# Two graph attention layers on one core: the rows of three layer norms stay in PSUM for VectorE, three buffers for x, and another order on every engine

## The chip, the cores and the metric

The kernel runs on one core of one Trainium2 chip. The time is the device time of one execution in microseconds (us); lower is better.

## What is computed

128 graphs of 128 nodes with 256 features each (fp32) go through two attention layers. With 8 heads of 32 features, layer 0 is, for each graph:

```python
q, k = heads(x @ Wq + bq), heads(x @ Wk + bk)
attn = softmax(q @ k.T / sqrt(32))
out  = sum over r in 0..3 of (attn * (adj == r)) @ heads(x @ Wv[r] + bv[r])
x1   = ln(x + out @ Wo + bo) * g1 + beta1
x2   = ln(x1 + gelu(x1 @ W1 + b1) @ W2 + b2) * g2 + beta2
```

and layer 1 is

```python
e    = leaky(q1 @ k1.T), masked where adj <= 0, with q1, k1, v1 from x2 without biases
o1   = ln(softmax(e) @ v1) * g1' + b1'
out  = ln(concat(o1, x2) @ Wffn.T) * g2' + b2' + x2
```

`ln` subtracts the mean of a row and multiplies with `1 / sqrt(variance + 1e-5)`.

## The kernel before, in words

The unit of work is a pair of graphs (G = 2), so there are 64 pairs. A pair is 256 rows; a tile of rows is [128 nodes, 2 graphs, 256 features], a transposed one [128 features, 2 chunks, 256 nodes]. Most products are made of fp16 parts: a value is cut into a high part (ScalarE, a copy to fp16) and a low part (the rest, a subtraction on VectorE or GpSimd), and three matmuls stand for one. So nearly every tile goes through a transpose on TensorE into PSUM, a "high" on ScalarE, a "low" on VectorE, and back to TensorE.

A pair goes through these stages (names as in the code; the tile in PSUM is named for its job): x is loaded (`load_x`) and transposed (`xT0`); `q0`, `k0`; scores `s0_0` to `s0_3` and their softmax (maximum on VectorE, `exp_0` on ScalarE, the cut into high and low); a DMA transposes the probabilities; `by_edge_type` on VectorE multiplies them with the masks of the four edge types, `edges`; values `v0_0` to `v0_3`; attention `o0_0`, `o0_1`; its transpose `oT0`; output projection `y0`; residual and layer norm to `x1`; its transpose `yT0`; hidden layer `h_0` to `h_3` with gelu; `f`; residual and layer norm to `x2`; its transpose `xT1`; `q1`, `k1`, `v1`, scores `s1_0` to `s1_3`, softmax, DMA transpose, attention `o1_0`, `o1_1`; layer norm of `o1`; its transpose `oT1`; last product `w`; layer norm of `w`, plus x2; store.

Each engine has its program written out by hand: `steps(n)` on that engine lists which stage of which pair it does in step n, and the pairs overlap (`live(n - 5)` is work on pair n - 5). Engines run their lists strictly in order; every handover is a semaphore. The table `PE_BANKS` gives for each job on TensorE, in the order of TensorE's list, its bank of the eight of PSUM, its lag in steps, and the semaphore that says that the bank has been read; before a job TensorE waits until the job that had this bank before is done with (`bank_free`). So the order on TensorE, the banks and the order on the other engines depend on each other. SP issues all loads, stores and DMA transposes in the order of its own list, also each behind its waits.

A layer norm before the change has these steps. VectorE adds the residual (`residual_0` L1049, `residual_ff` L1060) and writes the rows to SBUF; it makes the statistics (L1023) and aggregates them (L1033); GpSimd adds eps and raises to -1/2 (`rstd`, L1202 and L1204); VectorE normalizes in SBUF (`normalize`, L1040); GpSimd multiplies with the gain and adds the shift (`x1_scaled` L1221, `x1_shifted` L1225, `x2_scaled` L1243, `x2_shifted` L1248). For `w` GpSimd also makes -mean * rstd (L1213, L1215), ScalarE normalizes (`last_rows_normed`, L837), and GpSimd multiplies with the gain (L1268) and adds to x2 + b2' (L1273). The layer norm of `o1` has no gain and shift at this place (they are in ScalarE's step behind the transpose, L847).

Of the kernel before, what the change touches and what calls it, by code (L numbers as in the profile page):

```python
# [14 lines left out]
G = 2  # L15
# [10 lines left out]
CONSTANTS = 10  # L26
DEPTH = 8
# [3 lines left out]
    ("q1", 6, 7, "q1_sb", 1, 1),  # L31
    ("yT0", 2, 6, "yT0_lo", 1, 1),
    ("edges", 5, 5, "p0_masked", 4, 4),
    ("k1", 1, 7, "k1_sb", 1, 1),
    ("h_0", 4, 6, "h_gelu", 4, 1),
    ("h_1", 2, 6, "h_gelu", 4, 2),
    ("h_2", 3, 6, "h_gelu", 4, 3),
    ("s1_0", 1, 7, "s1_leaky", 4, 1),
    ("s1_1", 7, 7, "s1_leaky", 4, 2),
    ("s1_2", 0, 7, "s1_leaky", 4, 3),  # L40
    ("s1_3", 6, 7, "s1_leaky", 4, 4),
    ("h_3", 4, 6, "h_gelu", 4, 4),
    ("o1_0", 2, 8, "o1_scaled", 2, 1),
    ("o1_1", 3, 8, "o1_scaled", 2, 2),
    ("o0_0", 1, 5, "o0_added", 2, 1),
    ("s0_0", 0, 4, "p0_lo", 4, 1),
    ("s0_1", 4, 4, "p0_lo", 4, 2),
    ("s0_2", 6, 4, "p0_lo", 4, 3),
    ("s0_3", 2, 4, "p0_lo", 4, 4),
    ("xT0", 7, 3, "xT0_lo", 1, 1),  # L50
    ("o0_1", 3, 5, "o0_added", 2, 2),
    ("f", 5, 6, "f_added", 1, 1),
    ("v0_0", 3, 4, "v0_lo", 4, 1),
    ("v0_1", 1, 4, "v0_lo", 4, 2),
    ("oT0", 0, 5, "oT0_lo", 1, 1),
    ("oT1", 4, 8, "oT1_affine", 1, 1),
    ("v0_2", 5, 4, "v0_lo", 4, 3),
    ("v0_3", 0, 4, "v0_lo", 4, 4),
    ("y0", 4, 5, "y0_added", 1, 1),
    ("w", 3, 8, "w_normed", 1, 1),  # L60
    ("xT1", 6, 6, "xT1_lo", 1, 1),
    ("v1", 4, 7, "v1_lo", 1, 1),
    ("q0", 2, 3, "q0_sb", 1, 1),
    ("k0", 7, 3, "k0_sb", 1, 1),
# [16 lines left out]
            "q1_sb", "k1_sb", "v1_hi", "s1_leaky", "p1_exp", "p1_hi", "oT1_hi", "w_normed",  # L81
# [3 lines left out]
    "dve": ["v0_lo", "p0_max", "p0_lo", "p0_masked", "o0_recip", "o0_added", "y0_added", "y0_stats", "y0_mean", "y0_normed",  # L85
            "f_added", "f_stats", "f_mean", "f_normed", "v1_lo", "adj1_mask", "p1_max", "o1_recip", "o1_scaled", "o1_stats",
            "o1_mean", "o1_normed", "w_stats", "w_mean",
# [16 lines left out]
def build(nc, a, out):  # L104
# [12 lines left out]
    with ExitStack() as ctx:  # L117
# [44 lines left out]
        y0 = sb("y0", [G, D])  # L162
# [4 lines left out]
        f = sb("f", [G, D])  # L167
# [8 lines left out]
        w_n = sb("w_n", [G, D])  # L176
        w_shift = sb("w_shift", [G])
# [46 lines left out]
        with nc.Block() as block:  # L224
# [38 lines left out]
            def _(pool):  # L263
# [10 lines left out]
                nc.gpsimd.memset(minus_one[:], -1.0).then_inc(s_const, 1)  # L274
# [89 lines left out]
        def landed(m):  # L364

            return 16 * (m // 2) + 16
# [20 lines left out]
        with nc.Block() as block:  # L387

            @block.sync
            def _(sp):  # L390
                def load_x(m):
                    u = m % 2
                    if past(m - 1):
                        sp.wait_ge(S["xT0_ps"], m - 1)
                        sp.wait_ge(S["x_plus_bo"], m - 1)
                    sp.dma_start(x_sb[u][:], x_d[bass.ds(m * G, G)].rearrange("g t d -> t g d")).then_inc(S[f"x_in_{u}"], 16)
# [33 lines left out]
                def steps(n):  # L430
                    if live(n - 2):
                        transpose_probs_0(n - 2, 0)
                        transpose_probs_0(n - 2, 1)
                    if live(n - 1):
                        load_adj0(n - 1)
                    if live(n - 5):
                        transpose_probs_1(n - 5, 0)
                        transpose_probs_1(n - 5, 1)
                    if live(n):
                        load_x(n)  # L440
                    if live(n - 3):
                        load_adj1(n - 3)
                    if live(n - 6):
                        store(n - 6)
# [5 lines left out]
            def _(pe):  # L450
# [34 lines left out]
                def transpose_x(m):  # L485
                    u = m % 2
                    bank_free("xT0", m)
                    pe.wait_ge(S[f"x_in_{u}"], landed(m))
# [158 lines left out]
                def steps(n):  # L647
                    if live(n - 7):
                        queries_keys_1(n - 7, "q1", wq1)
                    if live(n - 6):  # L650
                        transpose_x1(n - 6)
                    if live(n - 5):
                        transpose_edges(n - 5)
                    if live(n - 7):
                        queries_keys_1(n - 7, "k1", wk1)
                    if live(n - 6):
                        hidden(n - 6, 0)
                        hidden(n - 6, 1)
# [686 lines left out]
```

## Time and profile before

| | |
|---|---|
| median of 3 runs | 2527.88 us (2527.27 to 2528.18) |
| the profiled execution, its own time | 2530.18 us |
| its span, first to last instruction | 2528.3 us |
| mean granted TensorE clock | 0.991 |
| busy: TensorE, VectorE, ScalarE, GpSimd | 96%, 84%, 88%, 76% |

The profiled execution is one execution; 1.9 us of its time lie outside the span, and it took 2.30 us more than the median of the runs. The busy shares are means over the whole span; a page of the profile also has the span in 40 slices, the groups of instructions, and a line of time for each engine. Two instructions of an engine can overlap in the line of time by a little, so the distance from start to start is what an instruction costs its engine, and is shorter than its own duration.

### The profile page before, as it was taken

The page shows a single profiled execution, that of the slowest core. Times are in us where ns is not written, and L with a number is a line of the kernel's source. Part 1 is how long each engine was busy: PE and PEld are TensorE (multiplying, and loading weights), DVE is VectorE, ACT ScalarE, POOL GpSimd, SP SyncE. Part 2 cuts the span into 40 slices and gives each one's busy share as a digit, 9 for nine tenths or more (in the row PEclk, how much of TensorE's full clock was granted, in tenths as well). Part 3 has the DMA queues.
Part 4 walks back from the last instruction along what each step waited for, and adds up shares of the span by engine and source line. Part 5 has one row for each costly group of instructions (what it writes and reads, how often), then busy time and mean ns, then how long its engine had stood idle before and what let it go on. Part 6 is the DMA issues. An engine that isn't in the chain of part 4 may idle for free. (4 is left out here: it accounts for less than half of the span.)

```text
span 2528.3 us, 83141 instructions
## 1 busy us (share of the span) xinstructions
PE 2430.5 (96%) x31496; PEld 1984.4 (78%) x31496; DVE 2122.6 (84%) x3730; ACT 2212.6 (88%) x6224; POOL 1925.9 (76%) x2126
## 2 busy tenths in 40 slices
PE   3899999999999999999999999999999999999984
PEld 2678888888888888888888888878888888888873
DVE  3788888888889888889888888888888888888863
ACT  4699999989989989989989989989989989999973
POOL 1477787787788778778778778778778778778774
PEclk9999999999999999999999999999999999999997
DMA  5234433533433433443442442442443443443332
GB/s 135 58 55 83 93 61 80 93 67 75 93 71 71 93 75 67 93 78 63 94 82 59 94 83 59 93 87 59 88 92 57 85 94 60 81 93 61 77 64 47
DMA packets 610636, 196.75 MB, mean 78 GB/s; under 512 B 539328, under 2 KB 609472, under 8 KB 610240
## 3 DMA queue, kind: packets, MB, share of 16 engines
q1 hardware_dynamic: 607072, 188.02, 38.5%
q8 instruction: 253, 4.15, 0.7%
q10 hardware_dynamic: 3168, 3.41, 0.5%
q14 instruction: 143, 1.17, 0.1%
HBM read 40.38 MB, written 16.78 MB: 23 GB/s over the span
## 5 line engine op out<-in xcount | busy, mean ns | idle before, releaser
L982 DVE TENSOR_TENSOR pm<-pT,bank 128x4096 f16<-128x4096 f16 x256 | 567.6, 2279 | 0.0
L459 PE MATMUL bank<-wv,xT 128*128 128x512 f16 (+1 forms) x2304 | 456.6, 344 | 0.0
L1172 POOL TENSOR_TENSOR h<-h_f,h 128x512 f16<-128x512 f32 x256 | 297.3, 1174 | 117.5 <-ACT h L730 117.5
L459 PE MATMUL bank<-yT,w 128*128 128x256 f16 x3072 | 356.8, 273 | 1.2 <-DVE yT L944 1.2
L754 ACT ACTIVATE bank<-bank,p_nmax 128x128 f32<-128x128 f32 x1024 | 353.9, 364 | 4.4 <-DVE p_nmax L968 4.3
L459 PE MATMUL bank<-w,h 128*128 128x256 f16 x3072 | 347.3, 273 | 2.8 <-POOL h L1172 2.8
L459 PEld LDWEIGHTS bank<-wv,xT 128*128 128x128 f16 x2304 | 225.2, 98 | 148.3 <-issue 0.5
L743 ACT ACTIVATE p<-p,p_nmax 128x128 f32<-128x128 f32 x1024 | 336.0, 437 | 1.3 <-DVE p_nmax L961 0.6
L459 PEld LDWEIGHTS bank<-yT,w 128*128 128x128 f16 x3072 | 295.1, 98 | 42.8 <-issue 1.6
L459 PEld LDWEIGHTS bank<-w,h 128*128 128x128 f16 x3072 | 296.5, 98 | 37.4 <-issue 2.9
L1172 POOL TENSOR_TENSOR p1h<-p,p1h 128x512 f16<-128x512 f32 x256 | 296.6, 1159 | 30.5 <-ACT p1h L784 30.4
L563 PE MATMUL bank<-v,pm 128*128 128x64 f16 (+1 forms) x8192 | 243.2, 184 | 4.7 <-issue 4.7
L563 PEld LDWEIGHTS bank<-v,pm 128*128 128x128 f16 x8192 | 235.7, 96 | 5.8 <-issue 4.8
L754 ACT ACTIVATION_READ_ACCUMULATOR bank<-bank,p_nmax 128x1 f32 x1024 | 238.1, 232 | 0.0
L1180 POOL TENSOR_SCALAR edge_rows<-adj_i 128x256 f16<-128x256 int32 x256 | 213.4, 851 | 25.1 <-DMA adj_i<-in_adj_dram 21.1
L944 DVE TENSOR_TENSOR v<-bank,v 128x512 f16<-128x512 f32 (+1 forms) x384 | 215.4, 589 | 11.3 <-ACT v L790 4.8
L1268 POOL TENSOR_TENSOR w_n<-w_n,g2b_row 128x512 f32<-128x512 f32 x64 | 81.6, 1274 | 187.8 <-ACT w_n L837 187.8
L722 ACT ACTIVATE h_f<-bank,bff_col 128x256 f32<-128x256 f32 x512 | 209.1, 481 | 1.5 <-PE bank L459 0.7
L459 PE MATMUL bank<-xT,wq 128*128 128x256 f16 x1536 | 191.1, 275 | 11.3 <-DVE xT L944 11.3
L1040 DVE TENSOR_SCALAR o<-o,o_mv,o_rs 128x256 f32<-128x256 f32 x128 | 152.4, 1230 | 54.1 <-POOL o_rs L1204 54.1
L459 PE MATMUL bank<-xT,wk 128*128 128x256 f16 x1536 | 189.4, 273 | 0.0
L944 DVE TENSOR_TENSOR p0h<-bank,p0h 128x512 f16<-128x512 f32 x256 | 167.9, 674 | 21.0 <-ACT p0h L828 21.0
(127 smaller groups left out, 5663.7 us busy)
## 6 DMA issues: line engine op xcount, KB each, us to landing
x_sb<-in_x_dram SPq DMA_DIRECT2D x64, 256.0 KB, 3.4
adj_i<-in_adj_dram SPq DMA_DIRECT2D x128, 128.0 KB, 2.8
out_dram<-x2b SPq DMA_DIRECT2D x64, 256.0 KB, 2.3
pT<-p0h SPq DMA_TRANSPOSE x128, 4.9
pT<-p1h SPq DMA_TRANSPOSE x128, 4.7
pm<-in_L_gnn_W_dram ACTq DMA_DIRECT2D x1, 1024.0 KB, 13.6
pm<-in_L_gnn_W_dram SPq DMA_DIRECT2D x1, 1024.0 KB, 16.9
h_f<-in_L_gnn_Wffn_dram SPq DMA_DIRECT2D x1, 512.0 KB, 10.3
```

The lines of the kernel that those rows point to most:

```text
L459: last = nc.tensor.matmul(o, l, r, start=(first and k == 0), stop=(k == len(todo) - 1))
L563: last = nc.tensor.matmul(to, pm0[g][:, s, r, hd], v, start=(r == 0 and s == 0), stop=(r == REL - 1 and s == 0))
L722: last = nc.scalar.activation(h_f[:, c], ps(f"h_{i}")[:, (c % 2) * T:(c % 2 + 1) * T], ACT.Gelu, bias=bff_col[:, c:c + 1])
L743: last = nc.scalar.activation(p1[:, r, g, c], p1[:, r, g, c], ACT.Exp, bias=p1_nmax[:, r, g, c:c + 1])
L754: last = nc.scalar.activation(ps(f"s0_{r}")[:, at:at + P], ps(f"s0_{r}")[:, at:at + P], ACT.Exp, bias=p0_nmax[:, r, g, c:c + 1], accum_out ...
L944: return V_.tensor_tensor(to, source, high, ALU.subtract)
L982: V_.tensor_tensor(pm0[g][:, s], pT0[g][:, s].unsqueeze(1).broadcast_to([P, REL, HEADS, P]), edges[:, g].unsqueeze(2).broadcast_to([P, REL ...
L1040: V_.tensor_scalar(rows_in(name, g), rows_in(name, g), mv[:, g, 0:1], rs[:, g:g + 1], ALU.subtract, ALU.mult).then_inc(S[name + "_normed"], 1)
L1172: return V_.tensor_tensor(to, source, high, ALU.subtract)
L1180: last = V_.tensor_scalar(edge_rows[:, :, r], adj0_i[:], float(r), None, ALU.is_equal)
L1268: V_.tensor_tensor(w_n[:], w_n[:], both(g2b_row), ALU.mult).then_inc(S["out_scaled"], 1)
```

## The change

Three things are changed.

First, three layer norms. The rows of `y0`, `f` and `w` stay in PSUM: the residual is added into the bank, and statistics read the bank. Gain and shift are done by VectorE in two passes of one `scalar_tensor_tensor` per graph each (12 for a pair): (rows - mean) * gain in the bank, and then rows * rstd + shift (for `w`: + x2 + b2') into x1, x2 or x2b. The steps of GpSimd and ScalarE named above go, and the tiles y0, f, w_n and w_shift with them. The layer norm of `o1` is as before (`attention_normed_1`).

Second, `x_sb` has three buffers, and x + bo is written into `x_sb` itself, once TensorE has transposed it; `load_x` of pair m waits for `y0_added` of pair m - 3.

Third, all five lists and the banks are in another order; DEPTH is 6 in place of 8.

```diff
-DEPTH = 8
+DEPTH = 6
+XR = 3
...
                 def load_x(m):
-                    u = m % 2
-                    if past(m - 1):
-                        sp.wait_ge(S["xT0_ps"], m - 1)
-                        sp.wait_ge(S["x_plus_bo"], m - 1)
+                    u = m % XR
+                    if past(m - XR + 1):
+                        sp.wait_ge(S["y0_added"], m - XR + 1)
...
-                    return ps("w")[:, g * D:(g + 1) * D] if name == "w" else {"y0": y0, "f": f, "o1": o1}[name][:, g]
+                    return o1[:, g] if name == "o1" else ps(name)[:, g * D:(g + 1) * D]
...
+                def centred_gained(name, gain, m):
+
+                    mv = ln[name][1]
+                    dve.wait_ge(S[name + "_mean"], 2 * m + 2)
+                    for g in range(G):
+                        last = V_.scalar_tensor_tensor(rows_in(name, g), rows_in(name, g), mv[:, g, 0:1], gain[:],
+                                                       ALU.subtract, ALU.mult)
+                    last.then_inc(S[name + "_gained"], 1)
+
+                def scaled_added(name, to, added, m):
+
+                    rs = ln[name][3]
+                    dve.wait_ge(S[name + "_gained"], m + 1)
                     dve.wait_ge(S[name + "_rstd"], m + 1)
                     for g in range(G):
-                        V_.tensor_scalar(rows_in(name, g), rows_in(name, g), mv[:, g, 0:1], rs[:, g:g + 1], ALU.subtract,
-                                         ALU.mult).then_inc(S[name + "_normed"], 1)
+                        last = V_.scalar_tensor_tensor(to[:, g], rows_in(name, g), rs[:, g:g + 1], added(g), ALU.mult, ALU.add)
+                    return last
+
+                def rows_x1(m):
+                    if past(m):
+                        dve.wait_ge(S["yT0_ps"], m)
+                        dve.wait_ge(S["x1_plus_b2"], m)
+                    scaled_added("y0", x1, lambda g: beta1_row[:], m).then_inc(S["x1_ready"], 1)
...
+                def rows_out(m):
+                    dve.wait_ge(S["x2_plus_b"], m + 1)
+                    scaled_added("w", x2b, lambda g: x2b[:, g], m).then_inc(S["out_ready"], 1)
...
-                    V_.tensor_tensor(flat(y0[:]), ps("y0")[:], flat(xbo[u][:]), ALU.add).then_inc(S["y0_added"], 1)
+                    V_.tensor_tensor(ps("y0")[:], ps("y0")[:], flat(x_sb[u][:]), ALU.add).then_inc(S["y0_added"], 1)
...
-                    V_.tensor_tensor(xbo[u][:], x_sb[u][:], both(bo_row), ALU.add).then_inc(S["x_plus_bo"], 1)
+                    pool.wait_ge(S["xT0_ps"], m + 1)
+                    V_.tensor_tensor(x_sb[u][:], x_sb[u][:], both(bo_row), ALU.add).then_inc(S["x_plus_bo"], 1)
```

The lists themselves are long. Three places of them follow. The first is TensorE in the middle of the program, from the output projection (`wo,oT`) to the transposes of x1 (`ident,x`), before:

```order
L459 MATMUL bank<-wo,oT 128x256 x12
L459 MATMUL bank<-wv,xT 128x512 x12
L459 MATMUL bank<-wffn,oT 128x256 x6
L459 MATMUL bank<-wffn,xT_1 128x256 x6
L459 MATMUL bank<-wffn,oT 128x256 x6
L459 MATMUL bank<-wffn,xT_1 128x256 x6
L476 MATMUL bank<-ident,x_1 128x128 x4
L459 MATMUL bank<-wv,xT_0 128x256 x12
L459 MATMUL bank<-xT,wq 128x256 x12
L459 MATMUL bank<-xT,wk 128x256 x12
L459 MATMUL bank<-xT_1,wq 128x256 x12
L476 MATMUL bank<-ident,x 128x128 x4
```

and with the change:

```order
L454 MATMUL bank<-wo,oT 128x256 x12
L506 MATMUL bank<-bv_rows,ones 128x512 x2
L454 MATMUL bank<-wv,xT_0 128x256 x12
L454 MATMUL bank<-wv,xT 128x512 x12
L454 MATMUL bank<-wffn,oT 128x256 x6
L454 MATMUL bank<-wffn,xT_1 128x256 x6
L454 MATMUL bank<-wffn,oT 128x256 x6
L454 MATMUL bank<-wffn,xT_1 128x256 x6
L471 MATMUL bank<-ident,x 128x128 x4
```

The transposes of x1 have moved ahead of q0, k0, q1 and the transposes of x2 (`ident,x_1`), so less work lies between y0 and them.

The second place is VectorE in the middle, from the normalizing of y0 to the first maximum of the scores of layer 1, before:

```order
L1040 TENSOR_SCALAR y<-y,y_mv,y_rs 128x256 x2
L1023 BN_STATS w_st<-bank 128x6 x2
L944 TENSOR_TENSOR v<-bank,v 128x16x32
L944 TENSOR_TENSOR xT_1<-bank,xT_1 128x512
L1033 BN_AGGR w_mv<-w_st 128x2 x2
L944 TENSOR_TENSOR v<-bank,v 128x8x32 x2
L944 TENSOR_TENSOR v<-bank,v 128x16x32 x2
L944 TENSOR_TENSOR yT<-bank,yT 128x512
L982 TENSOR_TENSOR pm_0<-pT_0,bank 128x4096 x2
L982 TENSOR_TENSOR pm_1<-pT_1,bank 128x4096 x2
L961 TENSOR_REDUCE p_nmax<-p 128x4
```

and with the change, from the low part of the transposed x1 (`yT`) on; recip and the scaling of o1 follow on the last row in both:

```order
L929 TENSOR_TENSOR yT<-bank,yT 128x512
L1008 BN_STATS w_st<-bank 128x6 x2
L940 TENSOR_SCALAR neg_mask<-adj_i 128x256
L929 TENSOR_TENSOR xT_1<-bank,xT_1 128x512
L929 TENSOR_TENSOR v<-bank,v 128x16x32
L1019 BN_AGGR w_mv<-w_st 128x2 x2
L1034 SCALAR_TENSOR_TENSOR bank<-bank,w_mv,g2b_row 128x256 x2
L967 TENSOR_TENSOR pm_0<-pT_0,bank 128x4096
L1044 SCALAR_TENSOR_TENSOR x2b<-bank,w_rs,x2b 128x256 x2
L967 TENSOR_TENSOR pm_0<-pT_0,bank 128x4096
L967 TENSOR_TENSOR pm_1<-pT_1,bank 128x4096 x2
L946 TENSOR_REDUCE p_nmax<-p 128x4
```

Between the low part of `yT` and the scores stand now all of the norm of w, `neg_mask`, and the low parts of x2 and of one piece of v.

The third place is the end of the program. GpSimd's last rows before:

```order
L1202 TENSOR_SCALAR w_ve<-w_mv 128x2
L1204 TENSOR_TENSOR w_rs<-w_ve,minus_half 128x2
L1213 TENSOR_TENSOR w_shift<-w_mv,w_rs 128x2
L1215 TENSOR_TENSOR w_shift<-w_shift,minus_one 128x2
L1268 TENSOR_TENSOR w_n<-w_n,g2b_row 128x512
L1273 TENSOR_TENSOR x2b<-x2b,w_n 128x512
```

and VectorE's last rows with the change:

```order
L1026 TENSOR_SCALAR o<-o,o_mv,o_rs 128x256 x2
L1008 BN_STATS w_st<-bank 128x6 x2
L1019 BN_AGGR w_mv<-w_st 128x2 x2
L1034 SCALAR_TENSOR_TENSOR bank<-bank,w_mv,g2b_row 128x256 x2
L1044 SCALAR_TENSOR_TENSOR x2b<-bank,w_rs,x2b 128x256 x2
```

GpSimd keeps only the first two of its six rows there; VectorE ends the norm itself.

## Rows read from the trace of the kernel before

**Rows 1.** The page, busy time of each engine over the span.
```profile
PE 2430.5 (96%) x31496; PEld 1984.4 (78%) x31496; DVE 2122.6 (84%) x3730; ACT 2212.6 (88%) x6224; POOL 1925.9 (76%) x2126
```
**Rows 2.** Busy time by stretch: span us, PE, PEld, DVE, ACT, POOL, clock, DMA, GB/s.
```profile
163.25:2386.45 2223.20, 2223.01 (x29031) 1822.39 (x29028) 1938.69 (x3423) 2023.77 (x5723) 1772.38 (x1947) 1.00 0.41 79
1000.92:1038.60 37.68, 37.68 (x494) 30.91 (x493) 32.85 (x59) 34.31 (x100) 30.07 (x34) 1.00 0.37 79
```
**Rows 3.** Line of time, TensorE, one step: start us, us, what, count.
```profile
1008.02 1.48 PE L459 MATMUL bank<-wo,oT 128*128 128x256 f16 x12
1009.34 2.75 PE L459 MATMUL bank<-wv,xT 128*128 128x512 f16 x12
...
1020.23 0.60 PE L476 MATMUL bank<-ident,x 128*128 128x128 f32 x4
...
1032.78 1.17 PE L526 MATMUL bank<-k,q 32*128 32x128 f32 x32
```
**Rows 4.** Line of time, VectorE, the same step.
```profile
1009.54 0.69 DVE L1049 TENSOR_TENSOR y<-bank,xbo 128x512 f32<-128x512 f32 x1
...
1012.46 0.24 DVE L1033 BATCH_NORM_AGGREGATE y_mv<-y_st 128x2 f32<-128x6 f32 x2
...
1021.50 0.69 DVE L944 TENSOR_TENSOR yT<-bank,yT 128x512 f16<-128x512 f32 x1 [1.64 <-ACT yT L821]
1022.10 8.87 DVE L982 TENSOR_TENSOR pm<-pT,bank 128x4096 f16<-128x4096 f16 x4
```
**Rows 5.** Line of time, GpSimd, the same step.
```profile
1013.20 0.71 POOL L1204 TENSOR_TENSOR y_rs<-y_ve,minus_half 128x2 f32<-128x2 f32 x1
...
1017.25 1.27 POOL L1225 TENSOR_TENSOR x<-x,beta_row 128x512 f32<-128x512 f32 x1
```
**Rows 6.** Groups of instructions: what, count | busy us, mean ns | idle before.
```profile
L1040 DVE TENSOR_SCALAR o<-o,o_mv,o_rs 128x256 f32<-128x256 f32 x128 | 152.4, 1230 | 54.1 <-POOL o_rs L1204 54.1
...
L1007 DVE TENSOR_TENSOR o<-bank,o_lo 128x256 f32<-128x256 f32 x128 | 53.6, 419 | 4.0 <-ACT o_lo L771 4.0
...
L1040 DVE TENSOR_SCALAR f<-f,f_mv,f_rs 128x256 f32<-128x256 f32 x128 | 51.4, 444 | 10.8 <-POOL f_rs L1204 10.5
...
L1023 DVE BATCH_NORM_STATS2 w_st<-bank 128x6 f32<-128x256 f32 x128 | 48.3, 419 | 20.8 <-PE bank L459 20.8
...
L1023 DVE BATCH_NORM_STATS2 o_st<-o 128x6 f32<-128x256 f32 x128 | 47.2, 408 | 0.0
```
**Rows 7.** Line of time, TensorE, the filling of the pipeline.
```profile
84.98 1.47 PE L459 MATMUL bank<-xT,wq 128*128 128x256 f16 x12 [1.55 <-DVE xT L944]
...
88.31 0.63 PE L476 MATMUL bank<-ident,x 128*128 128x128 f32 x4 [0.55 <-POOL x L1225]
...
90.44 5.40 PE L459 MATMUL bank<-yT,w 128*128 128x256 f16 x48 [1.05 <-DVE yT L944]
...
115.70 1.47 PE L459 MATMUL bank<-xT,wq 128*128 128x256 f16 x12 [1.12 <-DVE xT L944]
```
**Rows 8.** Line of time, TensorE, the draining at the end.
```profile
2445.46 0.63 PE L476 MATMUL bank<-ident,x 128*128 128x128 f32 x4
...
2459.09 7.07 PE L459 MATMUL bank<-w,h 128*128 128x256 f16 x48 [2.83 <-POOL h L1172]
...
2474.70 0.60 PE L476 MATMUL bank<-ident,x 128*128 128x128 f32 x4
...
2491.10 1.09 PE L476 MATMUL bank<-ident,o 128*128 128x128 f32 x4 [6.35 <-DVE o L1040]
...
2504.49 0.83 PE L459 MATMUL bank<-v,pT 128*128 128x33 f16 x24 [1.53 <-DMA pT<-p1h]
```
**Rows 9.** Line of time, VectorE, its last instructions.
```profile
2519.93 0.41 DVE L1033 BATCH_NORM_AGGREGATE w_mv<-w_st 128x2 f32<-128x6 f32 x2
```
**Rows 10.** Line of time, GpSimd, the last layer norm.
```profile
2520.83 0.71 POOL L1204 TENSOR_TENSOR w_rs<-w_ve,minus_half 128x2 f32<-128x2 f32 x1
...
2524.56 1.26 POOL L1273 TENSOR_TENSOR x2b<-x2b,w_n 128x512 f32<-128x512 f32 x1
```

More of the change, by code:

```diff
@@ L25 @@
 BANKS = 8
-CONSTANTS = 10
-DEPTH = 8
+CONSTANTS = 9
+DEPTH = 6
+XR = 3
 PE_BANKS = [
[L31 to L64, printed above, removed]
@@ new lines @@
+    ("v0_0", 0, 2, "v0_lo", 4, 1),
+    ("v0_1", 4, 2, "v0_lo", 4, 2),
+    ("oT0", 6, 3, "oT0_lo", 1, 1),
+    ("oT1", 5, 6, "oT1_affine", 1, 1),
+    ("y0", 6, 3, "x1_ready", 1, 1),
+    ("v0_2", 5, 2, "v0_lo", 4, 3),
+    ("v0_3", 1, 2, "v0_lo", 4, 4),
+    ("v1", 0, 5, "v1_lo", 1, 1),
+    ("w", 7, 6, "out_ready", 1, 1),
+    ("yT0", 6, 3, "yT0_lo", 1, 1),
+    ("edges", 4, 2, "p0_masked", 4, 4),
+    ("xT1", 5, 4, "xT1_lo", 1, 1),
+    ("k0", 2, 1, "k0_sb", 1, 1),
+    ("h_0", 6, 3, "h_gelu", 4, 1),
@@ new lines @@
+    ("h_1", 2, 3, "h_gelu", 4, 2),
+    ("k1", 3, 4, "k1_sb", 1, 1),
+    ("q0", 1, 1, "q0_sb", 1, 1),
+    ("q1", 5, 4, "q1_sb", 1, 1),
+    ("h_2", 6, 3, "h_gelu", 4, 3),
+    ("h_3", 7, 3, "h_gelu", 4, 4),
+    ("s1_0", 0, 4, "s1_leaky", 4, 1),
+    ("s1_1", 5, 4, "s1_leaky", 4, 2),
+    ("s1_2", 2, 4, "s1_leaky", 4, 3),
+    ("s1_3", 6, 4, "s1_leaky", 4, 4),
+    ("o1_0", 1, 5, "o1_scaled", 2, 1),
+    ("o1_1", 7, 5, "o1_scaled", 2, 2),
+    ("o0_0", 0, 2, "o0_added", 2, 1),
+    ("s0_0", 6, 1, "p0_lo", 4, 1),
@@ L1145, in steps @@
[L1145 to L1147 removed]
+                    if live(n - 2):
+                        aggregate("y0", n - 2)
+                    if live(n - 1):
+                        probs_low_0(n - 1, 3)
+                    if live(n - 2):
+                        centred_gained("y0", g1_row, n - 2)
+                    if live(n - 1):
+                        values_low_0(n - 1, 1)
+                    if live(n - 2):
+                        rows_x1(n - 2)
@@ new lines, in steps @@
+                    if live(n):
+                        max_0(n, 0)
+                    if live(n - 4):
+                        statistics("o1", n - 4)
+                    if live(n - 1):
+                        attention_added_0(n - 1, 0)
+                    if live(n - 4):
+                        aggregate("o1", n - 4)
+                    if live(n):
+                        max_0(n, 1)
+                    if live(n - 1):
+                        attention_added_0(n - 1, 1)
+                    if live(n):
+                        max_0(n, 2)
```

546 lines of the change are left out of this document (243 added, 303 removed).

## The prediction

> **What bounds the kernel now.** I read the page first: TensorE is busy 96% of the span, VectorE 84%, ScalarE 88%, GpSimd 76% [rows 1]. Shares of a whole span mix stages, so next come the stretches. From 163.25 to 2386.45 us TensorE is busy 2223.01 of 2223.20 us at full clock, and one step of the program (one pair in, one pair out) takes 37.68 us, in which TensorE never idles while VectorE is busy 32.85 and GpSimd 30.07 us [rows 2]. 2223.20 / 37.68 is 59 steps. So in 88% of the span TensorE's own work is the time, and nothing that only makes another engine faster counts. What is left for such a change are the 163 us in which the pipeline fills and the 142 us in which it drains. There TensorE waits, and the waits say for what: low parts of x and x1 and the row x1 from GpSimd [rows 7], the hidden layer's low part, VectorE's normalized o1, the DMA transpose [rows 8]. The very last piece is a chain of small steps behind the last product [rows 9, 10].
>
> **The change part by part: the long middle.** TensorE issues the same matmuls in both kernels. The lists show that if a step of the old list is taken to begin behind `f`, each job works on the same pair relative to the transposes of x as before; the order changes only inside a step, and DEPTH 6 is a new numbering. So the term of the middle is 0. Jobs now have other neighbours, and a job costs up to 0.1 us more or less by its neighbour; that bounds it: 62 full steps x 0.1 = 6 us either way.
>
> That holds only if the others still deliver in time, which is the question of this change. VectorE loses the normalizing of y0 and f, two instructions each at 444 ns or less [rows 6], and gains 12 `scalar_tensor_tensor`, which the trace does not have. From below, nothing takes 256 fp32 elements of a row in less than the 408 ns of the statistics in SBUF; from above, 512 elements take 0.69 us [rows 4]. I take the nearest rows, 256 elements with one operand in PSUM: 419 ns [rows 6], which costs the engine about 0.35 us from start to start. 12 x 0.35 - 4 x 0.35 = +2.8, so 32.85 becomes some 35.7 of 37.68 us. It fits in sum, with 2 us for waits; GpSimd falls by six passes of 1.27 us [rows 5, 10] and two small ones to about 22, ScalarE by 1 us. These three are worth nothing in the middle.
>
> Does it fit in order? Two stretches decide.
>
> *y0 to x1.* TensorE had 1020.23 - 1009.34 = 10.9 us of other work between the end of y0 and the transposes of x1 [rows 3]. q0, k0 and q1 (12 matmuls of 256 columns each, 1.32 us as the output projection [rows 3]) and the transposes of x2 (about 0.44) have moved behind, two bias matmuls (0.3) ahead: 6.8 us are left. The chain took from 1009.54 [rows 4] to 1018.52 [rows 5], 9.0 us, with two passes of GpSimd and its waits in it. Now: residual and statistics 1.4, then aggregate and rstd 1.45 (1012.46 to 1013.91 [rows 4, 5]), with three other instructions of VectorE between that outlast it by 0.7, one pass 0.75, handovers 0.2: 4.5 us. 2.3 us of slack.
>
> *x1 to scores.* From the transposes of x1 to the scores of layer 0 TensorE had 1032.78 - 1020.23 = 12.55 us [rows 3]; with the three jobs and the transposes of x2 that moved in, 16.95. VectorE's low part of x1 started 1.27 us behind the transposes [rows 3, 4]. From there stand in its new list: four instructions of 512 elements at 0.60 (21.50 to 22.10 [rows 4]), four pairs of 256 at 0.7 (statistics of w, two passes over w, scaling of o1), neg_mask 0.6, aggregate 0.25, the four masks 8.8, recip 0.3: 15.15. With handovers VectorE has emptied the banks of o1, which the scores take, 16.5 us behind the transposes of x1. Slack: 0.4 us. This is the tightest place that I found. The others (bank of h_1 behind k0, bank of s1_3 behind the second gelu) also have about 0.4, but they hang on ScalarE, which has less to do than before.
>
> A rule of the Trainium skill ("VectorE: DVE Perf Modes", section "The TRN2 errata") gives an operation out of PSUM 62 cycles, 65 ns, more than one out of SBUF, and its "Rules for kernel authors" advise copying to SBUF where many operations follow, which speaks against this change. Here the statistics of w out of PSUM take 419 ns and those of o1 out of SBUF 408: 11 ns, not 65 [rows 6]. By the page the four new instructions of this stretch would take 0.26 of its 0.4 us; by the trace, almost nothing. In neither case does TensorE wait.
>
> *The port.* The normalizing of o1 takes 1230 ns, the same instruction on f 444 [rows 6]: behind the rstd of o1 GpSimd goes on with a pass over SBUF. In the new list it stands behind the same rstd, with the scaling of o0 and x2 + b2' on GpSimd behind it, but five instructions of VectorE later. My walk puts it at the end of these two. I count nothing saved.
>
> *The queues.* `load_x` is issued behind two DMA transposes but has a third buffer and waits for a residual of three pairs ago; the store now holds SP until the norm of w is done, and behind it stand only the load of the edges, two steps ahead of use, and a transpose which waits for later data anyhow. x + bo on GpSimd waits for the transposes of x, long done by then. Each 0.
>
> **Filling.** In the third step before, TensorE waits 1.55 (low part of x) + 0.55 (x1) + 1.05 (low part of x1) and in the fourth 1.12 us [rows 7]. With only 0.3 + 2.6 us of work between y0 and x1 as long as w and v1 do not exist, the chain of 4.5 us now shows with about 1.7 us in these two steps and 0.4 in the fifth, while the other waits fall under it, since k0 stands between the transposes of x1 and h_0. 1.7 + 1.7 + 0.4 - 4.27 = -0.5. Bounds: -3, if most of the waits of now go, and +4, twice the new wait more.
>
> **Draining.** Pair 63 has no younger work beside it. Its x1 at 2445.46 comes 4.5 us earlier (9.0 to 4.5, as above), and so does f at 2459.09, which waits for the hidden layer [rows 8]. v1 now stands in the wait of w for oT1, 0.9 us more. From there the waits for DMA and o1 follow each other as before [rows 8], so all keep -5.4. At the very end: the aggregate starts at 2519.93 [rows 9], rstd is there at 2521.54 and GpSimd's last pass ends at 2525.82 [rows 10]. The first pass now lies beside rstd and the second ends 0.85 us behind it, at 2522.4: -3.4. Together -8.8; bounds -3.4 (the earlier x1 is lost in a later wait) and -12 (f to x2 shows as well, two passes of GpSimd more).
>
> **Sum.** 0 - 0.5 - 8.8 = -9.3 us. The profiled execution of 2530.18 us becomes 2520.9; it is 2.30 above the median of the runs, so against that median of 2527.88 I forecast **2518.6 us**, 0.37% faster. By itself this case reaches from 2509 to 2526. A measurement of this kernel can tell about 0.2% (5 us) from no change.
>
> **Rivals.** *(a) The slack of 0.4 us is not there, and VectorE sets the step (slower).* It decides from 0.45 us a piece for the new instructions on, in the stretch from x1 to the scores, or any 0.4 us lost there. At 0.55 us each the four cost 0.8, TensorE waits 0.4 in each of 62 steps: +25, 2544 us; at the upper bound of 0.6 it is 2556. For it: an unknown price, and VectorE at 95%. Against: all neighbours of 256 elements lie at 408 to 444 ns. *(b) The port.* If GpSimd still holds the normalizing of o1 up, it takes 2.3 us and not 0.7, the low part of the second probabilities comes 1.6 us later, and the transposes of o1, which take its bank, wait about 0.2 us a step: +12, 2531 us, no change. For it: 1230 against 444 ns [rows 6]. The Trainium skill ("SBUF — State Buffer", section "Who interferes with whom") has a port pair that VectorE in a two-port mode and GpSimd lock against each other for a whole instruction; those rows agree. The new two-pass instructions have one operand in SBUF and by that page stay clear of it. *(c) The ends do not gain.* The earlier x1 is lost behind ScalarE and the DMA transposes and only the last 3.4 us come in: 2524.5, the border of no change. *(d) The change frees GpSimd and that is worth something in the middle.* Not possible while TensorE is at 100% there [rows 2]; the chance is 0, and part of the forecast is that it isn't worth anything.
>
> **How the numbers follow.** Forecast 0.58, (c) 0.14, (b) 0.11, (a) 0.17. Faster by over 0.2% (below 2522.8): four fifths of the forecast, half of (c) and what of (a) and (b) is so small that the ends outweigh it, 0.6 in all. Slower (above 2533): (a) and a little of (b), 0.17. The rest, 0.23, is within 0.2%. The range takes in the forecast's own, (c), (b) and the smaller half of (a): 2508 to 2536.
>
> **What would show it.** Right: a step of 37.6 to 37.8 us in the middle with TensorE at 100%; VectorE at about 95% there, GpSimd near 60%; `scalar_tensor_tensor` at some 420 ns; from the last aggregate of w to its last row 2.5 us, not 5.9; x1 about 4.5 us behind y0. Wrong: a step above 37.9, with TensorE idle before the scores of layer 0 for VectorE's scaling of o1 (a), or before the transposes of o1 for a low part of the probabilities (b); new instructions over 500 ns; or waits of TensorE while the pipeline fills that sum to more than before.

## The result, and the profile after

The changed kernel takes **2522.11 us** (median of 11 runs, 2520.62 to 2525.42); the kernel before took 2529.03 in the same session (11 runs). The ratio is 0.9975, 95% interval [0.9965, 0.9984]: 0.25% faster, some 6.3 us (the two medians themselves are 6.9 us apart). The forecast was -9.3 us. The profiled execution is 2524.12 us, of which the span is 2522.3; before it was 2530.18 with 2528.3, so the two profiles differ by 6.0 us of span, and they can be laid beside each other.

The page of the profile after, busy time over the span:

```profile
PE 2428.8 (96%) x31496; PEld 1977.3 (78%) x31496; DVE 2222.7 (88%) x4242; ACT 2173.6 (86%) x6096; POOL 1424.9 (56%) x1613
```

Busy time by stretch, after (columns as in [rows 2]):

```profile
1000.00:1037.70 37.70, 37.70 (x500) 30.85 (x497) 34.41 (x68) 33.72 (x97) 22.23 (x25) 1.00 0.37 79
200.00:2380.00 2180.00, 2179.93 (x28488) 1781.99 (x28487) 1988.98 (x3824) 1950.87 (x5503) 1285.55 (x1446) 1.00 0.41 78
```

GpSimd lost a quarter of its work, 76% to 56% against [rows 1], and TensorE is busy all the time in the middle as in [rows 2]. VectorE has 34.4 us per step, not 35.7.

The groups of VectorE after, from 200 to 2380 us (what, count | busy us, mean ns | idle before):

```profile
L1034 DVE SCALAR_TENSOR_TENSOR bank<-bank,w_mv,g2b_row 128x256 f32<-128x256 f32 x115 | 50.9, 488 | 2.1
...
L1044 DVE SCALAR_TENSOR_TENSOR x<-bank,y_rs,beta_row 128x256 f32<-128x256 f32 x116 | 50.1, 473 | 0.0
...
L1008 DVE BATCH_NORM_STATS2 w_st<-bank 128x6 f32<-128x256 f32 x116 | 43.6, 417 | 0.0
...
L1026 DVE TENSOR_SCALAR o<-o,o_mv,o_rs 128x256 f32<-128x256 f32 x116 | 42.1, 404 | 0.0
...
L940 DVE TENSOR_SCALAR neg_mask<-adj_i 128x256 bf16<-128x256 int32 x58 | 16.3, 280 | 0.1
```

The new passes take 473 to 488 ns each, not 419; two in a row last 0.87 us, so one costs some 0.39 us from start to start. The normalizing of o1 went from 1230 ns [rows 6] to 404, and `neg_mask` from 609 to 280 ns in the same stretch: that is why VectorE has less work than forecast although its new instructions cost more.

Where the 6.0 us are is read from TensorE's line of time, by the starts of f, the second product of the feed forward; f(2) is that of pair 2. Before (a row of the filling, then f(61); start us, us):

```profile
169.62 5.40 PE L459 MATMUL bank<-w,h 128*128 128x256 f16 x48
...
2392.34 5.40 PE L459 MATMUL bank<-w,h 128*128 128x256 f16 x48
```

The same two of the kernel after, and then its filling and its draining:

```profile
54.67 0.61 PE L506 MATMUL bank<-bv_rows,ones 32*128 32x512 f16 x2 [4.22 <-DVE p0h L929]
...
85.82 0.63 PE L471 MATMUL bank<-ident,x 128*128 128x128 f32 x4 [1.73 <-DVE x L1044]
...
115.73 0.63 PE L471 MATMUL bank<-ident,x 128*128 128x128 f32 x4 [1.73 <-DVE x L1044]
...
131.15 1.91 PE L558 MATMUL bank<-v,pm 128*128 128x64 f16 x64 [0.83 <-ACT p L732]
...
151.63 0.63 PE L471 MATMUL bank<-ident,x 128*128 128x128 f32 x4 [0.78 <-DVE x L1044]
...
172.53 5.40 PE L454 MATMUL bank<-w,h 128*128 128x256 f16 x48
...
2395.23 5.40 PE L454 MATMUL bank<-w,h 128*128 128x256 f16 x48
...
2456.24 5.40 PE L454 MATMUL bank<-w,h 128*128 128x256 f16 x48
...
2485.42 1.09 PE L471 MATMUL bank<-ident,o 128*128 128x128 f32 x4 [6.52 <-DVE o L1026]
...
2497.61 0.84 PE L454 MATMUL bank<-v,pT 128*128 128x33 f16 x24 [5.27 <-DMA pT<-p1h]
2501.74 0.84 PE L454 MATMUL bank<-v,pT 128*128 128x33 f16 x24 [3.28 <-DMA pT<-p1h]
```

| Stretch | before, us | after, us | difference | forecast |
|---|---|---|---|---|
| start of the span to f(2) | 169.62 | 172.53 | +2.9 | -0.5 |
| f(2) to f(61), 59 steps | 2222.72 | 2222.70 | 0.0 | 0 |
| f(61) to f(63) | 66.75 | 61.01 | -5.7 | |
| f(63) to the end | 69.2 | 66.1 | -3.1 | |
| draining, f(61) to the end | 136.0 | 127.1 | -8.9 | -8.8 |

The middle and the draining are as forecast, and the whole miss is the filling. The first transposes of x even start 0.7 us earlier after (36.97 against 37.69), so the filling behind them lost 3.6. Of these 1.8 are idle time of TensorE: from those transposes to f(2) it is busy 114.19 of 131.93 us before and 116.00 of 135.56 after. The other 1.8 are the same matmuls taking longer.

Most of it is lost late. Of the 3.6 us, 3.06 lie between f(0) and f(2) (stretch, its length, TensorE busy, clock, DMA, GB/s; before, then after):

```profile
100.92:169.62 68.70, 67.16 (x874) 1.00 0.35 63
```

```profile
100.77:172.53 71.76, 67.91 (x871) 1.00 0.30 61
```

TensorE idles 2.3 us more there, and its matmuls take 0.75 us more at full clock. In four of the runs below (`dve_plus1`, `gp_plus3`, `port_o1`, `drain_order`) this stretch takes 71.75 to 71.77 us, so it is the kernel's and not the execution's. The 0.57 us that are left, from the first transposes to f(0), are no finding: the changed kernel and four variants with the same lists up to there take 62.1 to 63.9 us for that piece.

The last layer norm after, on VectorE (before: [rows 9, 10]):

```profile
2517.13 0.41 DVE L1019 BATCH_NORM_AGGREGATE w_mv<-w_st 128x2 f32<-128x6 f32 x2
2517.58 0.89 DVE L1034 SCALAR_TENSOR_TENSOR bank<-bank,w_mv,g2b_row 128x256 f32<-128x256 f32 x2
2518.89 0.88 DVE L1044 SCALAR_TENSOR_TENSOR x2b<-bank,w_rs,x2b 128x256 f32<-128x256 f32 x2 [0.42 <-POOL w_rs L1231]
```

From the start of the aggregate to the last row it takes 2.64 us; it was 2519.93 to 2525.82, 5.89. That is -3.25, the last term of the draining almost exactly.

### The profile page after: what moved, and what is told of

The parts are those of the page before. It is cut to its first block and busy times, and to the rows that moved or that the text cites. A ratio compares the mean times of both kernels' runs of the same rounds, so it can differ in the third digit from the quotient of the medians.

```text
span 2522.3 us, 83017 instructions
## 1 busy us (share of the span) xinstructions
PE 2428.8 (96%) x31496; PEld 1977.3 (78%) x31496; DVE 2222.7 (88%) x4242; ACT 2173.6 (86%) x6096; POOL 1424.9 (56%) x1613
## 5 line engine op out<-in xcount | busy, mean ns | idle before, releaser
L454 PE MATMUL bank<-wv,xT 128*128 128x512 f16 (+1 forms) x2304 | 441.3, 346 | 0.0
L454 PEld LDWEIGHTS bank<-yT,w 128*128 128x128 f16 x3072 | 300.5, 98 | 36.5 <-DVE yT L929 1.8
L929 DVE TENSOR_TENSOR v<-bank,v 128x512 f16<-128x512 f32 (+1 forms) x384 | 222.1, 592 | 51.2 <-ACT v L786 43.5
L558 PEld LDWEIGHTS bank<-v,pm 128*128 128x128 f16 x8192 | 230.2, 96 | 13.3 <-issue 2.8
L953 DVE TENSOR_REDUCE p_nmax<-bank 128x4 f32<-128x512 f32 x256 | 173.2, 677 | 69.0 <-PE bank L521 68.9
L750 ACT ACTIVATION_READ_ACCUMULATOR bank<-bank,p_nmax 128x1 f32 x1024 | 231.2, 226 | 0.0
L718 ACT ACTIVATE h_f<-bank,bff_col 128x256 f32<-128x256 f32 x512 | 215.1, 477 | 13.5 <-PE bank L454 12.7
L929 DVE TENSOR_TENSOR p0h<-bank,p0h 128x512 f16<-128x512 f32 x256 | 175.5, 685 | 35.3 <-ACT p0h L824 35.3
L946 DVE TENSOR_REDUCE p_nmax<-p 128x4 f32<-128x512 f32 x256 | 173.2, 677 | 21.5 <-ACT p L732 15.7
L1229 POOL TENSOR_SCALAR o_ve<-o_mv 128x2 f32<-128x2 f32 x64 | 14.2, 223 | 309.1 <-DVE o_mv L1019 309.1
```

Of the source, the lines that this page charges most:

```text
L454: last = nc.tensor.matmul(o, l, r, start=(first and k == 0), stop=(k == len(todo) - 1))
L558: last = nc.tensor.matmul(to, pm0[g][:, s, r, hd], v, start=(r == 0 and s == 0), stop=(r == REL - 1 and s == 0))
L718: last = nc.scalar.activation(h_f[:, c], ps(f"h_{i}")[:, (c % 2) * T:(c % 2 + 1) * T], ACT.Gelu, bias=bff_col[:, c:c + 1])
L750: last = nc.scalar.activation(ps(f"s0_{r}")[:, at:at + P], ps(f"s0_{r}")[:, at:at + P], ACT.Exp, bias=p0_nmax[:, r, g, c:c + 1], accum_out ...
L929: return V_.tensor_tensor(to, source, high, ALU.subtract)
L946: V_.tensor_reduce(flat(p1_nmax[:, r]), p1[:, r].rearrange("p g c j -> p (g c) j"), AX_X, ALU.max, negate=True).then_inc(S["p1_max"], 1)
```

## The experiments

Theory at the start: the step is TensorE's; VectorE's order between the transposes of x1 and the scores has some 0.4 us of slack; GpSimd's free time is worth nothing; the draining gains by the shorter chains. Rivals: VectorE's sum decides and not one stretch, GpSimd's load matters, the new order and not the passes brings the gain.

### How much room VectorE and GpSimd have in the middle

Two kernels put 1 and 3 more passes on VectorE, in the stretch from the transposes of x1 to the scores, into a tile that nobody reads (the first one's; in the second the range is 3):

```diff
@@ steps of VectorE
+                        for i in range(1):
+                            V_.scalar_tensor_tensor(scratch[:, i], rows_in("w", 0), ln["w"][3][:, 0:1], g2b_row[:], ALU.mult, ALU.add)
                         rows_out(n - 5)
```

> The changed kernel with one more scalar_tensor_tensor of 256 elements per step on VectorE (rows of w in PSUM into a spare tile), in the stretch between the transposes of x1 and the scores of layer 0. One such instruction costs its engine 0.39 us there. Theory: TensorE sets the step, and this stretch has a slack of about 0.44 us (o1 scaled at 1035.34, scores at 1035.84 in the changed kernel's trace), so the time stays within 0.1% of 2522 us. Rival: VectorE is already close enough to the bound that anything added shows, 62 x 0.39 = +24 us, 1.0% slower than the changed kernel.

> The same with three more instructions, 1.17 us per step. Theory (slack of the stretch): 1.17 - 0.44 = 0.7 us of new wait of TensorE before the scores of layer 0 in each of 62 steps, +45 us, about 2567 us. Rival (only VectorE's sum counts): 34.4 + 1.2 = 35.6 us busy of 37.68, so no change, 2522 us.

One more (`dve_plus1`): 2528.01 us (2526.16 to 2530.85), ratio to before 0.9999 [0.9989, 1.0008], some 6 us more than the change, which is over the 0.1% that I had allowed and far under the rival's 24 us; its steps are 37.74 us on the mean from f(2) to f(61), 0.06 longer, though no wait of TensorE for VectorE is listed. Three more (`dve_plus3`): 2577.51 us, 1.0193 [1.0178, 1.0208], steps of 38.52, 0.85 longer. The waits of TensorE, three more, 200 to 2380 us (in all, times, longest), and its busy times there:

```profile
PE bank L522 <- DVE o L1103: 44.8, 57, 1.2
```

```profile
200.00:2380.00 2180.00, 2135.17 (x27906) 1743.87 (x27905) 2006.63 (x3900) 1912.26 (x5380) 1256.81 (x1411) 1.00 0.40 77
```

The wait is where the prediction put it: the scores of layer 0 for the banks that VectorE empties by scaling o1. One pass of 0.39 us costs 0.06 a step, three of 1.17 cost 0.85: both give a slack of 0.32 to 0.33 us. It is a slack of the order. With three more VectorE is busy 92% of the stretch, and 8% idle time elsewhere helps nothing.

GpSimd with three more passes (`gp_plus3`) of 512 elements between SBUF tiles, behind the last low part of the hidden layer (the same diff, with `tensor_tensor` on `nc.gpsimd`):

> The changed kernel with three more passes of 512 fp32 elements per step on GpSimd (3.8 us, into a spare tile), behind the low parts of h. Theory: what was taken off GpSimd is worth nothing in the middle, the time stays within 0.1% of 2522 us, with a step of 37.68 us. Rival: the room on GpSimd is what lets the new order hold, then its chains come late and the time rises by 1% or more.

2522.49 us, 0.9976 [0.9966, 0.9986], as without them, while GpSimd's busy time in 200 to 2380 us rose from 1285.55 to 1499.67. Its freed time as such is worth nothing: rival (d) of the prediction, at zero.

### The passes without the order, and the order without the passes

One norm each in the kernel before, with its old order. `w_alone` makes the norm of w in its bank, `y0_alone` the one that makes x1:

```diff
-    ("w", 3, 8, "w_normed", 1, 1),
+    ("w", 3, 8, "out_ready", 1, 1),
@@ steps of VectorE
                         aggregate("w", n - 6)
+                        w_gained(n - 6)
...
                         by_edge_type(n - 2, 0, 0)
+                    if live(n - 6):
+                        rows_out(n - 6)
```

```diff
-    ("y0", 4, 5, "y0_added", 1, 1),
+    ("y0", 4, 5, "x1_ready", 1, 1),
@@ steps of VectorE
+                    if live(n - 3):
+                        y0_gained(n - 3)
+                        rows_x1(n - 3)
                     if live(n - 1):
                         x_low(n - 1)
-                    if live(n - 3):
-                        normalize("y0", n - 3)
```

> The kernel before, in its old order, with only the norm of w changed: gain and shift as two passes of VectorE over the bank, no w_n. Theory: the middle is TensorE's and stays (step 37.7 us), the end of the program loses two passes of GpSimd and one of ScalarE behind the last aggregate: -3.3 us, about 2525.7 against the kernel before in the same runs. Rival (in the old order there is no room on VectorE for four instructions between the second mask and the scores): a wait of TensorE in the middle of over 0.1 us a step, 2535 or more. Filling and the draining up to the last product: within 0.5 us of the kernel before.

> The kernel before, in its old order, with only the first norm changed: x1 is made by two pairs of passes of VectorE over bank 4. Theory (the prediction's draining term): x1 of pair 63 is ready some 4 us earlier and TensorE starts f(63) 3 to 5 us earlier, with the last norm as before; the end is then 2 to 5 us earlier, unless the middle pays: bank 4 is now held until x1 is ready, about 0.2 us before the next v1 needs it. If the whole gain in the draining comes from the chain of x1 alone, f(63) moves by as much as in the changed kernel (2.85 us or more); if it comes from the new order, f(63) moves by under 1 us. Filling, rival to 'the order costs it': f(2) starts no later than before (169.6 us) here if the new order is what costs 2.9 us there; it starts 1 us or more later if the passes themselves are.

Both are slower than before: `w_alone` 2564.63 us, 1.0135 [1.0121, 1.0148]; `y0_alone` 2551.06 us, 1.0078 [1.0065, 1.0091]. TensorE in one step of `w_alone`:

```profile
1010.30 1.17 PE L526 MATMUL bank<-k,q 32*128 32x128 f32 x32 [0.33 <-DVE o L1085]
```

The steps of `w_alone` are 38.26 us (1013.63 to 1051.89 from f to f): laid beside a step of before, 0.39 of the 0.58 is added in front of these scores, the rest ahead of the mask's matmuls. So my theory for this kernel fell and its rival held: in the old order VectorE has no room there. Only its end is as expected, 66.3 us from f(63) on against 69.2. In `y0_alone` a step is 37.90, and all of the 0.23 us lie ahead of v1, which waits for bank 4. The draining shows it as well:

```profile
2463.00 1.48 PE L459 MATMUL bank<-wv,xT 128*128 128x256 f16 x12 [1.28 <-DVE x L1059]
...
2479.24 7.01 PE L459 MATMUL bank<-w,h 128*128 128x256 f16 x48 [2.80 <-POOL h L1190]
```

The earlier x1 gave f(63) almost nothing: TensorE goes from f(61) to f(63) in 65.71 us, against 66.75 before and 61.01 after. f still waits for the hidden layer's low part, 2.80 us against 2.83 in [rows 8]. The chain is not quite alone here, as v1 waits 1.28 us for bank 4 on the way; how much of the gain that wait hides is not shown.

The other way round (`y0_gpsimd`), the changed kernel in its new order with gain and shift of the first norm back on GpSimd:

```diff
-                        centred_gained("y0", g1_row, n - 2)
@@ rows_x1, VectorE
-                    scaled_added("y0", x1, lambda g: beta1_row[:], m).then_inc(S["x1_ready"], 1)
+                    for g in range(G):
+                        last = V_.tensor_scalar(y0[:, g], rows_in("y0", g), mv[:, g, 0:1], rs[:, g:g + 1], ALU.subtract, ALU.mult)
@@ GpSimd, behind the rstd of y0
+                        x1_scaled(n - 1)
+                        x1_shifted(n - 1)
```

> The changed kernel, its order kept, with gain and shift of the first layer norm back on GpSimd: VectorE normalizes the rows out of PSUM into SBUF, GpSimd makes two passes. The chain from y0 to x1 (5.0 us in the changed kernel's trace, with x1 ready 1.65 us before TensorE comes to it) grows by two passes of 1.27 us and their handovers, about 2.9, less one pass of VectorE, 0.8. Theory: the shorter chain is what permits the new order; x1 is then late by 0.2 to 0.5 us in each of 62 steps, plus some us in the filling and draining: 2535 to 2560 us. Rival: where the passes run makes no difference as in the old order, 2522 to 2526 us.

2574.82 us, 1.0183 [1.0167, 1.0198], more than the 2560 expected at most. Waits of TensorE, 200 to 2380 us:

```profile
PE bank L472 <- POOL x L1243: 21.1, 57, 0.4
```

The new order asks for x1 earlier than two passes of GpSimd can give it, 38.23 us a step. And from f(61) to f(63) it takes 65.59 us. The order alone saves 1.2 us there, the short chain alone 1.0, both together 5.7: in the old order the transposes of x1 stand behind jobs that wait for others, in the new one x1 is asked for first and, by the passes, is there. (The order alone has the shorter norms of f and w with it.)

The filling of the same run was not expected to say so much. From f(0) to f(2) it takes 78.60 us, against 71.76 with the passes and 68.70 before:

```profile
120.55 1.09 PE L472 MATMUL bank<-ident,x 128*128 128x128 f32 x4 [3.91 <-POOL x L1243]
```

So in the new order the passes on the first norm save 6.8 us of the filling, where TensorE waits 3.91 us for x1 and not 1.73.

### The port

Two more passes of GpSimd, now behind x2 + b2', so that GpSimd is at work while VectorE normalizes o1 (in the changed kernel GpSimd ends at 1004.93 of its step and the normalizing begins 0.1 us before that point):

```diff
@@ steps of GpSimd
                         residual_shift_1(n - 4)
+                        for i in range(2):
+                            V_.tensor_tensor(scratch[:, i], both(g1_row), both(b2_row), ALU.add)
```

> The changed kernel with two more passes of GpSimd over SBUF (1.27 us each) behind x2 + b2', so that GpSimd is at work while VectorE normalizes o1. Theory (the two engines hold each other up for an operation that is in SBUF alone): the normalizing goes from 404 ns back to some 1200, and TensorE waits for o1 or for what stands behind it on VectorE; by the prediction's rival (b) 0.2 us a step, +12 us on the changed kernel, about 2534. Rival (the 1240 ns before had another cause, or the 1.6 us fit into slack): normalizing at 404 and no change, or at 1200 and still no change, 2522.

2566.45 us, 1.0145 [1.0131, 1.0159]. The group of VectorE and the waits of TensorE, 200 to 2380 us:

```profile
L1027 DVE TENSOR_SCALAR o<-o,o_mv,o_rs 128x256 f32<-128x256 f32 x114 | 158.7, 1431 | 0.0
```

```profile
PE bank L472 <- DVE p0h L930: 26.2, 57, 0.8
```

The same instruction on the same data takes 404 ns with GpSimd idle and 1431 with GpSimd at work; three passes at another place (`gp_plus3`) left it at 404. So the mechanism of rival (b) is there, and its price is higher than the prediction's: VectorE loses 2.05 us, TensorE 0.68 a step (38.36 us from f to f; 0.46 of it is idle time before the transposes of o1), some 44 us in all and not 12. That GpSimd is done in time is what the change rests on in silence. The Trainium skill ("SBUF — State Buffer", section "Who interferes with whom") has a port pair that VectorE in a two-port mode and GpSimd lock against each other. This run agrees, and the passes of this change, with an operand in PSUM, stayed at their 473 to 488 ns.

### The two ends

`drain_order`: for the last pair, everything that the DMA transposes of its probabilities wait for goes ahead of pair 62's work on ScalarE, GpSimd and VectorE. GpSimd's x2 + b2' of the last two pairs also goes ahead of the rstd of o1, which the expectation does not mention.

```diff
@@ steps of ScalarE; GpSimd's low parts and VectorE's fourth maximum likewise
+                    if n == PAIRS + 2:
+                        exp_1(n - 3, 2)
+                        probs_high_1(n - 3, 2)
+                        exp_1(n - 3, 3)
+                        probs_high_1(n - 3, 3)
                     if live(n - 4):
                         attention_affine_1(n - 4)
@@ steps of GpSimd
+                    if live(n - 4) and n >= PAIRS + 2:
+                        residual_shift_1(n - 4)
                     if live(n - 4):
                         rstd("o1", n - 4)
```

> The changed kernel, with the lists of ScalarE, GpSimd and VectorE altered for the last pair only: the second half of the exponentials and high and low parts of layer 1 for pair 63 stand ahead of the affine of pair 62 (its low part on GpSimd too), the fourth maximum ahead of the normalizing of o1. Theory: attend_1(63) waits for transposes by DMA whose input lies behind pair 62's work, so it starts 3 to 5 us earlier and the end comes 2.5 to 5 us earlier than in the changed kernel, about 2518. Rival (the DMA transposes are late for another reason, their own queue or the exponentials): no more than 0.5 us, 2522. Filling and middle as in the changed kernel within 0.5 us.

**2516.87 us** (2516.24 to 2520.46), 0.9951 [0.9938, 0.9965]: some 12 us faster than before, 6 faster than the change. TensorE at the end:

```profile
2493.30 0.76 PE L454 MATMUL bank<-v,pT 128*128 128x33 f16 x24 [1.76 <-DMA pT<-p1h]
2495.01 0.84 PE L454 MATMUL bank<-v,pT 128*128 128x33 f16 x24 [0.95 <-DVE x2b L1049]
2500.36 1.09 PE L471 MATMUL bank<-ident,o 128*128 128x128 f32 x4 [4.50 <-DVE o L1031]
```

The waits of 5.27 and 3.28 us shrank to 1.76 and 0.95. From f(63) (2455.36 here) to the second half of the attention it takes 39.65 us, not 45.50: 5.85 us, a little over the theory.

The other 0.5 us up to the end come with the move of x2 + b2', which no longer runs beside the normalizing of o1. Pair 63's, in the changed kernel and in `drain_order`:

```profile
2505.82 1.67 DVE L1026 TENSOR_SCALAR o<-o,o_mv,o_rs 128x256 f32<-128x256 f32 x2 [1.24 <-POOL o_rs L1231]
```

```profile
2499.48 0.73 DVE L1031 TENSOR_SCALAR o<-o,o_mv,o_rs 128x256 f32<-128x256 f32 x2 [1.63 <-POOL o_rs L1238]
```

That is the port again, as in `port_o1`. The two moves were not run apart.

For the filling two tries on top of it. `drain_fill` has TensorE do the transposes of the edges ahead of those of x1 in the first steps; `fill_low_x` also k0, with VectorE's low part of x ahead of its rows x1 (the diff is that of `fill_low_x`; in `drain_fill` only the edges move):

```diff
@@ steps of TensorE
+                    if live(n - 2) and n <= 5:
+                        transpose_edges(n - 2)
+                    if live(n - 1) and n <= 5:
+                        queries_keys_0(n - 1, "k0", wk0)
                     if live(n - 3):
                         transpose_x1(n - 3)
@@ steps of VectorE
+                    if live(n) and n <= 4:
+                        x_low(n)
                     if live(n - 2):
                         rows_x1(n - 2)
```

> The kernel with the altered draining, and in the four steps that fill the pipeline the transposes of the edges ahead of the transposes of x1, so that 0.6 us of TensorE's work lies in its wait for x1. Theory: f(2) starts 1.2 to 2 us earlier than in the changed kernel (172.53 us), and the end of the program with it: about 2516.5, the fastest of all. Rival (the wait for x1 ends a chain that sets the next step too, VectorE's or ScalarE's): f(2) moves by under 0.5 us.

> The kernel with the altered draining. While the pipeline fills, VectorE makes the low part of x ahead of the rows x1, and TensorE takes the edges and k0 ahead of the transposes of x1. Theory: what costs 3.06 us from f(0) to f(2) against the kernel before is that the low part of x stands behind the passes that make x1, so that k0 and x1 come one after the other into TensorE's wait; with the low part of x first, k0 lies in the wait for x1: 1 to 2.5 us of the 3.06 come back (f(2) - f(0) of 69.3 to 70.8 us, not 71.75), and the time is about 2515.3. Rival (TensorE then waits as long for x1, or for the low parts of the values): under 0.5 us, as with the edges alone.

Neither theory held. `drain_fill` takes 2516.79 us, 0.9944 [0.9932, 0.9957], which can't be told from `drain_order`; f(0) to f(2) takes 71.77 us, as in the change (71.76; before 68.70). TensorE in its filling:

```profile
84.06 0.62 PE L491 MATMUL bank<-ident_h,edge_rows 128*128 128x128 f16 x8 [0.86 <-DVE v L936]
84.93 0.63 PE L471 MATMUL bank<-ident,x 128*128 128x128 f32 x4 [0.25 <-DVE x L1051]
86.12 1.47 PE L454 MATMUL bank<-xT,wk 128*128 128x256 f16 x12 [0.57 <-DVE xT L936]
```

The wait of 1.73 is cut into three of 1.68 together. `fill_low_x` is no better than `drain_order`: 2519.72 us, 0.9959 [0.9945, 0.9972], and in its profile 72.6 us from f(0) to f(2), 0.85 us more:

```profile
88.92 2.78 PE L454 MATMUL bank<-yT,w 128*128 128x256 f16 x24 [1.50 <-DVE yT L938]
```

Now h_0 waits 1.50 us for the low part of x1, behind 0.86 us for the values. Whatever goes first on VectorE, 1.7 to 2.4 us show in this step: values, x and x1 all need it in the same stretch.

Is it the passes or the order that costs the filling? From f(0) to f(2):

| | GpSimd makes x1 | VectorE makes x1 |
|---|---|---|
| old order | 68.70 us (before, `w_alone`) | 73.74 us (`y0_alone`) |
| new order | 78.60 us (`y0_gpsimd`) | 71.76 us (after) |

In the old order the passes lengthen the filling by 5.0 us; in `y0_alone` they stand ahead of the low part of x, for which TensorE then waits 2.56 us, and v1 waits 1.90 us for bank 4. In the new order they shorten it by 6.8 us. So neither is the cause by itself: the new order asks for x1 sooner, and the passes bring back most of what that costs. Whether the old order could be kept in the first steps was not tried.

## Why the prediction was right, and where not

**The number.** -9.3 forecast, -6.3 measured. The measured median lies within the range and on the side of the forecast, and what is missing is one term, the filling. The narrower range of the forecast's own case, 2509 to 2526, does not follow from its bounds: added up as they stand they give 2507 to 2534. Of the signs named beforehand, the step (37.67 us), GpSimd (59% in the middle) and the last norm (2.64 us) came as said; VectorE has 91% and not 95, the new instructions take over 470 ns and not 420. One sign of being wrong was met: the waits while the pipeline fills sum to more than before.

**The middle** (0): right, 2222.72 against 2222.70 us for 59 steps. The bound of 6 us for new neighbours was not needed.

**Slack of 0.4 us from x1 to the scores:** measured 0.32 to 0.33 (1 and 3 more passes). It was partly luck, by two errors that point opposite ways: the four new passes of that stretch cost 0.39 and not 0.35 us each, and `neg_mask` in it fell by 0.33. With `neg_mask` at its old price the slack would be about zero (an estimate from these numbers, not a run), close to rival (a); the chance of 0.17 was not too high. The step y0 to x1 was forecast with 4.5 us and takes 5.0 (1012.26 to 1017.27 in one step).

**The port:** the prediction kept the normalizing of o1 at 1230 ns and counted nothing saved; it fell to 404. That was the step of the walk that put it at the end of GpSimd's two passes: it starts there, but what it would have collided with was just over (x2 + b2' ends at 1004.93, the normalizing starts at 1004.80). No time came of it, as VectorE doesn't set the step.

**Filling** (-0.5): wrong, +2.9. The new waits for x1 were forecast as 1.7, 1.7 and 0.4 and are 1.73, 1.73 and 0.78. The sentence that failed is "the other waits fall under it". Between f(0) and f(2), where the forecast comes to +1.0 (1.7 + 0.4 - 1.12), 3.06 were measured: 0.4 more for x1 in the fifth step; 0.43 for a low part of the values ahead of the transposes of x2 (0.22 and 0.21); 0.83 and not 0.42 us ahead of layer 0's attention; and 0.75 of matmuls that take longer among other neighbours, which the prediction had bounded for the middle and left out here.

Before f(0) the waits forecast as gone were paid back as well. In the third step 0.8 us came back and not 1.45. The wait of 3.99 us for the low part of x in the second step went, but the bias matmuls of the third and fourth values got one of 4.22 in its place: by the new bank table they need banks of the scores of the same pair. I had walked only the steps in which x1 exists. In both kernels the clock is below full behind such a wait: from 55 to 61 us the granted clock is 0.72 on the mean before and 0.75 after, between the levels of 1.2 and 2.4 GHz. Twelve matmuls took 2.72 instead of 1.47 us before (q0) and 4.14 instead of 2.76 after (values), so this makes hardly a difference between the two.

**Draining** (-8.8): the sum is right, -8.9, but not its reason. The prediction said that x1 of the last pair comes 4.5 us earlier and so does f, as f waits for the hidden layer. In [rows 8] the transposes of x1 at 2445.46 have no idle time before them: TensorE reached them when x1 was just there (GpSimd's pass ends at 2445.31), behind other waits. `y0_alone` shows what the chain gives in the old order, 1.0 us with its wait for bank 4, and `y0_gpsimd` what the order gives without it, 1.2; only both give 5.7. The step that failed is "and so does f": f follows x1 only because TensorE's new order has less ahead of it. That the number fits is luck in part. The next step, "all keep -5.4", was exceeded at first: the transposes of o1(62) stand 8.6 us ahead of before if the filling is taken off. Then 2.9 us were given back: ScalarE still had the affine of pair 62 ahead of the last exponentials, and the DMA transposes came late. `drain_order` takes them back and more. The last norm, -3.4 forecast, is -3.25 from the aggregate on.

**What was right for the wrong reason** came out by the experiments alone: the draining's -8.9 against -8.8 would have passed for a confirmation of the chain.

## What to carry to other kernels

Where one engine is busy all the time in the middle, price a change by its ends, and walk the filling from the first instruction, for each bank and each step until the pipeline is full, not only for the value that the change is about. A value that comes earlier helps only if the engine stands waiting for it: look for idle time before the row, and if there is none, the order has to ask for it earlier as well. Where two engines take turns on SBUF, the free moments of the one are part of the other's price: an instruction can cost three times as much because of what stands beside it.

## What was not expected of the hardware

`scalar_tensor_tensor` over 256 fp32 elements with one operand in a bank takes 473 to 488 ns, against 417 for the statistics over the same bank. A `tensor_scalar` over 256 fp32 elements between SBUF tiles takes 404 ns with GpSimd idle, 1240 in the kernel before and 1431 with GpSimd at work all through; the conversion of the adjacency, 280, 609 and 810 (`w_alone`). The passes with an operand in a bank showed nothing of the kind.
